# Linear attention in node blocks with its denominators as extra columns, inputs kept in DRAM, and relation sums at the head of an edge turn

### What does this kernel compute?

```python
xn = layernorm(x)
# linear attention
q, k, v = elu(xn @ Wq.T) + 1, elu(xn @ Wk.T) + 1, xn @ Wv.T           # by head
D_inv = 1 / maximum(einsum('bhnd,bhd->bhn', q, k.sum(axis=2)), 1e-6)
context = einsum('bhnd,bhne->bhde', k, v)
mix = (einsum('bhnd,bhde->bhne', q, context) * D_inv[..., None]) @ Wproj.T + bproj
# graph attention
h_all = einsum('nf,rof->rno', xn, W)
scores = leaky(h_src @ attn_src + h_dst @ attn_dst)                    # by edge type
w = exp(scores - maximum(segment_max(scores, dst), 0)[dst])
gnn = segment_sum(h_src * w / (segment_sum(w, dst) + 1e-12)[dst], dst)
x = x + gnn + mix
x = x + ffn(layernorm(x))
```

### Which lines change?

The transposed input of a block goes to a DRAM tensor and comes back in chunks of 512 nodes (`xq`). The linear stage goes by blocks of 128 nodes: queries as stationary operand, context and key sums side by side in `ctxk` (four extra columns for the four heads of a half), then a scaling by the reciprocal of 8 columns, two transposes, and the projection, with a lag of one and two blocks. The first six blocks of the block stage are peeled, and the first group's one-hots and the break sums are put among them. `arena2` is zeroed early. In an edge turn the relation sums move from between sends 12 and 13 of the turn before to the turn's head, the message one-hots are made in the turn itself in two buffers instead of three, `weigh(1)` moves ahead of the scores, and the loop covers six turns instead of three.

```diff
@@ SyncE
             def store_rows(b, s):
+                sp.wait_ge(S("xnT_ready"), b + 1)
+                sp.dma_start(xnT_d.ap()[ds(b * P, P), :], xnT[:, s, :, :]...).then_inc(S("xnT_stored"), 16)
...
             store_rows(FULL, 0)
+            def load_xq(qn):
+                if qn >= 2:
+                    sp.wait_ge(S("q_ps"), (qn - 1) * FC)
+                for j in range(min(4, NB - qn * 4)):
+                    b = qn * 4 + j
+                    sp.dma_start(xq[qn % 2][:, :, j * P:(j + 1) * P], xnT_d.ap()[b * P:(b + 1) * P, :]...).then_inc(S(f"xq_here{qn % 2}"), 16)
+            sp.wait_ge(S("xnT_stored"), 16 * NB)
+            load_xq(0)
+            sp.wait_ge(S("kv_ps"), NB)
+            load_xq(1)
+            load_dst(1)
+            for qn in range(2, NCH):
+                load_xq(qn)
@@ GpSimd
+            pool.wait_ge(S("brk_taken"), -(-NSG // 3))
+            g.memset(arena2[:, :], 0.0).then_inc(S("acc_zeroed"), 1)
             pool.wait_ge(S("xnT_ps"), NB)
...
-            for g_ in range(2):
-                gather(g_)
-            pool.wait_ge(S("q_ps"), FC * (NCH + 1))
-            g.memset(arena2[:, :], 0.0).then_inc(S("acc_zeroed"), 1)
-            for g_ in range(2, NSG):
+            for g_ in range(NSG):
                 gather(g_)
@@ ScalarE
+            for b in range(PEEL):
+                block_work(b, b % 2)
+                if b == 0: square_dst(0)
+                if b == 1: dst_one_hots(0)
+                if b == 2: square(0, 0, 0, SG // 2)
+                if b == 3: square(0, 0, SG // 2, SG)
+                if b == 4: one_hots(0, 0)
...
+            def elu_parts(qn):
+                for c in range(FC):
+                    act.wait_ge(S("q_ps"), qn * FC + c + 1)
+                    s_.activation(qT[:, qn % 2, c, 0:width(qn)], pb[c][:, 0:width(qn)], ACT.Relu).then_inc(S("qrelu_ready"), 1)
+                    act.wait_ge(S("q_ready"), qn * FC + c)
+                    s_.activation(q_exp[:, 0:width(qn)], pb[c][:, 0:width(qn)], ACT.Exp).then_inc(S("qexp_ready"), 1)
+            def take_turned(b):
+                act.wait_ge(S("attT_ps"), b + 1)
+                s_.activation(attT_lin[:, b % 2, :, :]..., pb[4 + b % 2][:, 0:FC * P], ACT.Copy).then_inc(S("attT_ready"), 1)
...
+            for b in range(NB):
+                if b % 4 == 0 and b // 4 + 1 < NCH:
+                    elu_parts(b // 4 + 1)
+                take_turned(b)
@@ ScalarE, turn
-                if more:
-                    square(n + 1, (u + 2) % 3, 0, 6)
+                so = (u + 1) % 2
+                if messages:
+                    square(n, so, 0, 4)
...
-                    square(n + 1, (u + 2) % 3, 12, SG)
-                    one_hots(n + 1, (u + 2) % 3)
+                if messages:
+                    square(n, so, 12, SG)
+                    one_hots(n, so)
                 act.wait_ge(S("fac_ps"), n + 1)
@@ TensorE, turn
+                sum_relations(n)
                 pe.wait_ge(S("asrc_ready"), n + 1)
...
-                send(11, 13)
-                if more:
-                    sum_relations(n + 1)
-                send(13, 16)
+                send(11, 16)
@@ TensorE, linear stage (queries as before, from xq)
+            def attend(b):
+                m, at = last_block(b), b % 4 * P
+                pe.wait_ge(S("q_ready"), (b // 4 + 1) * FC)
+                if b >= 2:
+                    pe.wait_ge(S("att_scaled"), b - 1)
+                for c in range(FC):
+                    ins = mm(pb[2 + b % 2][0:m, c * (P + 4):(c + 1) * (P + 4)], qT[:, b // 4 % 2, c, at:at + m], ctxk[:, c, :], start=True, stop=True)
+                ins.then_inc(S("att_ps"), 1)
+            def turn_over(b):      # waits att_scaled(b), attT_ready(b - 2); two transposes to pb[4 + b % 2]
+            def project(b):        # waits attT_ready(b), lin_added(b - 2); two matmuls to pb[6 + b % 2]
...
+            for b in range(NB + 2):
+                if b < NB:
+                    if b % 4 == 0 and b // 4 + 1 < NCH:
+                        queries(b // 4 + 1)
+                    attend(b)
+                if 1 <= b <= NB:
+                    turn_over(b - 1)
+                if b >= 2:
+                    project(b - 2)
@@ VectorE
             def block_work(b, s):
-                dve.wait_ge(S("xnT_ready"), b + 1)
-                cp(xnT_all[:, :, ds(b * P, P)], xnT[:, s, :, :]).then_inc(S("xnT_kept"), 1)
...
+            def scale_att(b):
+                m, s = last_block(b), b % 2
+                dve.wait_ge(S("att_ps"), b + 1)
+                parts = pb[2 + s][0:m, 0:FC * (P + 4)].rearrange("p (c k) -> p c k", c=FC)
+                own.link(ts(den_lin[0:m, s, :, :], parts[:, :, P:P + 4], 1e-6, None, ALU.max))
+                own.link(v.reciprocal(den_lin[0:m, s, :, :], den_lin[0:m, s, :, :]))
+                tt(att_lin[0:m, s, :]..., parts[:, :, 0:P]..., den_lin[0:m, s, :, :]..., ALU.mult).then_inc(S("att_scaled"), 1)
+            def add_lin(b):
+                dve.wait_ge(S("lin_ps"), b + 1)
+                tt(x_sb[0:m, b, :], x_sb[0:m, b, :], pb[6 + b % 2][0:m, 0:F], ALU.add).then_inc(S("lin_added"), 1)
+            elu(0)
+            for b in range(NB + 2):
+                if b < NB:
+                    scale_att(b)
+                    if b % 4 == 1 and b // 4 + 1 < NCH:
+                        elu(b // 4 + 1)
+                if b >= 2:
+                    add_lin(b - 2)
@@ VectorE, turn
                     rescale()
+                    weigh(1)
...
-                if messages:
-                    weigh(1)
                 add(0, 3)
```

More of the change, by code:

```diff
@@ L167, in build @@
         spare = sb("spare", [P, 2048])
-        oh = [t.rearrange("p (t d) -> p t d", t=SG) for t in (weights[:, 0:2048], weights[:, 2048:4096], spare[:, :])]
+        oh = [t.rearrange("p (t d) -> p t d", t=SG) for t in (weights[:, 0:2048], spare[:, :])]
         nat = weights[:, 0:2048]
@@ L176, in build @@
         wx_nat, wfx = nat[:, 0:1024].rearrange("p (c k) -> p c k", c=FC), nat[:, 1024:2048].rearrange("p (c k) -> p c k", c=FC)
+        xq = [t.rearrange("p (c n) -> p c n", c=FC) for t in (spare[:, 1024:2048], weights[:, 2560:3584])]
         wout = weights[:, 2560:3584].rearrange("p (c k) -> p c k", k=F)
@@ L194, in build @@
         vones = mixing([P, 2, FC, P + 1])
-        ctx_bd = sb("ctx_bd", [P, FC, P])
-        ks_bd = sb("ks_bd", [P, FC, P])
+        ctxk = sb("ctxk", [P, FC, P + 4])
         ctx_sb = sb("ctx_sb", [P, FC, P + 1])
[L198 to L205, removed]
+        spread = mixing([P, 1024])
+        qT = work[:, 0:2048].rearrange("p (s c n) -> p s c n", s=2, c=FC)
+        q_exp = work[:, 4900:5412]
+        att_lin = sb("att_lin", [P, 2, FC * P])
+        attT_lin = sb("attT_lin", [P, 2, FC, P])
+        den_lin = sb("den_lin", [P, 2, FC, 4])
         bproj_r, bout_r = kphi[0:1, 0, :], kphi[0:1, 1, :]
-        iota_i = qT0[:, 0, :].bitcast(I32)
-        spread = attT[:, :, :].rearrange("p c n -> p (c n)")
+        iota_i = kmin[:, :, :].rearrange("p s f -> p (s f)").bitcast(I32)
         SLOTS = 18
-        LOOPS = (NSG - 3) // 3
+        LOOPS = (NSG - 3) // 6
         idle = sb("idle", [P, 2])
-        ohT = edging([P, SG, P])
         sel = edging([P, R, SG, H])
@@ L286, in build @@
         DVE_BLOCKS = 16
-        NCH = FULL * P // 512
+        PEEL = 6
+        NCH = -(-NB // 4)
+        last_block = lambda b: TAIL if b == NB - 1 else P
+        width = lambda qn: min(512, N - qn * 512)
         block = ctx.enter_context(nc.Block())
@@ L342, in _ @@
             tiled = lambda name: a[name].rearrange("(c p) k -> p c k", p=P)
[L344 to L351, removed]
+            load_dst(2)
+            sp.wait_ge(S("lin_added"), NB + 2)
             sp.wait_ge(S("slice2_zeroed"), 1)
@@ L404, in _ @@
             own.link(g.memset(tile_row[:, :, C_BLK + 1], 0.0))
-            own.link(g.memset(ctx_bd[:, :, :], 0.0))
-            own.link(g.memset(ks_bd[:, :, :], 0.0))
+            own.link(g.memset(ctxk[:, :, :], 0.0))
             own.link(g.memset(vones[:, :, :, P:P + 1], 1.0))
@@ L511, in take_transposes @@
                 act.wait_ge(S("xnT_ps"), b + 1)
+                if not isinstance(b, int) or b >= 2:
+                    act.wait_ge(S("xnT_stored"), (b - 1) * 16)
                 s_.activation(xnT[:, s, :, :].rearrange("p c n -> p (c n)"), pb[s][:, 0:FC * P], ACT.Copy).then_inc(S("xnT_ready"), 1)
@@ L532, in _ @@
             take_transposes(0, 0)
[L533 to L549, removed]
             def square(n, so, t0, t1):
                 if t0 == 0:
-                    act.wait_ge(S("msg_ps"), (n + 1) * SG)
+                    act.wait_ge(S("msg_ps"), (n + 2) * SG)
                 for t in range(t0, t1):
@@ L559, in one_hots @@
                 s_.activation(oh[so], oh[so], ACT.Relu, bias=ones[:, 0:1], scale=-1.0).then_inc(S("oh_ready"), 1)
[L561 to L573, removed]
             def square_dst(n):
@@ L582, in dst_one_hots @@
```

(183 more changed lines are left out.)

67 lines of the change are left out of this document (31 added, 36 removed).

### What did one profiled run look like?

One profiled execution on the slowest core, in us unless ns is written; L12 is line 12 of the kernel. 1 busy time (PEld: TensorE's weight loads), 2 busy tenths in 40 slices (PEclk: granted clock), 3 DMA queues, 4 the chain that ended last, 5 costly groups with the idle time before them and its releaser, 6 DMA issues.

```text
span 1208.1 us, 17903 instructions
## 1 busy us (share of the span) xinstructions
PE 986.6 (82%) x4694; PEld 731.8 (61%) x4695; DVE 761.3 (63%) x1614; ACT 581.4 (48%) x1344; POOL 486.0 (40%) x515
## 2 busy tenths in 40 slices
PE   3999999999697697887777787777777737998798
PEld 2877777777354575665656565656566412433587
DVE  3622222224699267878888877878788885777233
ACT  2234343432323366666666656666665015774143
POOL 3100000003474207777777767777775051333000
PEclk9799999999798669899999989999999868999599
DMA  8122222222331315445454545454552100000011
GB/s 263 47 108 107 107 107 107 107 107 108 102 103 36 117 37 180 140 148 158 141 178 138 177 125 177 141 174 141 157 162 78 35 18 0 0 0 1 1 52 54
DMA packets 42400, 125.10 MB, mean 104 GB/s; under 512 B 9731, under 2 KB 21249, under 8 KB 35842
## 3 DMA queue, kind: packets, MB, share of 16 engines
q0 software_dynamic: 20288, 57.31, 17.2%
q1 hardware_dynamic: 18366, 64.28, 13.7%
q10 hardware_dynamic: 3716, 3.15, 0.8%
HBM read 93.16 MB, written 31.55 MB: 103 GB/s over the span
## 4 chain that ended last, share of the span: by engine, by line
PE 57%; DVE 25%; issue 6%; ACT 5%; DVEq 4%; POOL 2%; SPq 1%; DMA 0%; ACTq 0%; POOLq 0%
PE bank L801 15%; PE bank L895 10%; DVE arena L1260 5%; PE bank L866 5%; PE bank L880 4%; PE bank L1057 4%; PE bank L790 3%; DVE work L1220 3%; DVE arena L1251 3%; DVE work L1182 3%; DVE work L1229 2%; DVEq L51 2%; PE bank L977 2%; PE bank L984 2%; ACT work L670 2%
## 5 line engine op out<-in xcount | busy, mean ns | idle before, releaser
L441 POOL DMA_INDIRECT arena<-table,idxT x416 | 400.0, 961 | 200.8 <-issue 116.4
L1260 DVE TENSOR_TENSOR arena<-arena,bank 128x264 f32 x416 | 177.8, 427 | 73.0 <-PE bank L895 59.9
L895 PE MATMUL bank<-arena,weights 128*128 128x264 f32 x576 | 165.7, 422 | 40.1 <-DVE arena L1260 25.2
L801 PE MATMUL bank<-arena,spare 128*128 128x264 f32 x800 | 190.2, 392 | 7.1 <-ACT arena L527 7.1
L801 PEld LDWEIGHTS bank<-arena,spare 128*128 128x128 f32 x800 | 149.6, 192 | 31.2 <-ACT arena L527 7.5
L895 PEld LDWEIGHTS bank<-arena,weights 128*128 128x128 f32 x576 | 104.3, 201 | 63.5 <-DVE arena L1260 30.1
L866 PE MATMUL bank<-adst,work 128*128 x832 | 112.1, 293 | 18.4 <-issue 18.4
L1154 DVE COPY arena<-bank 128x264 f32<-128x264 f32 x100 | 43.2, 432 | 131.6 <-PE bank L801 131.6
L1251 DVE TENSOR_TENSOR arena<-arena,bank 128x1024 f32<-128x1024 f32 x104 | 124.8, 1202 | 1.7 <-ACT arena L624 1.1
L866 PEld LDWEIGHTS bank<-adst,work 128*128 128x128 f32 x832 | 108.0, 210 | 27.1 <-issue 26.1
L429 POOL TENSOR_TENSOR x_sb<-x_sb,bproj_b 128x6400 f32<-128x6400 f32 x1 | 13.7, 13698 | 253.8 <-PE bank L783 253.8
(11 more groups left out here) (268 smaller groups left out, 1512.4 us busy)
## 6 DMA issues: line engine op xcount, KB each, us to landing
dst_bc<-dstl SPq DMA_DIRECT2D x26, 1024.0 KB, 5.3
table<-arena SPq DMA_DIRECT2D x25, 1056.0 KB, 3.9
arena<-table,idxT POOLq DMA_INDIRECT x416
x_sb<-in_x SPq DMA_DIRECT2D x1, 3072.0 KB
out<-spare SPq DMA_DIRECT2D x24, 128.0 KB
arena<-in_L_gnn_W ACTq DMA_DIRECT2D x1, 2048.0 KB
tiles<-arena SPq DMA_DIRECT2D x1, 1032.0 KB, 5.8
weights<-in_L_mix_Wkv ACTq DMA_DIRECT2D x1, 512.0 KB
```

The source lines that it names most:

```text
L441: g.indirect_dma_start(rows[:, g_ % 3, t, :], None, table_rows, bass.IndirectOffsetOnAxis(idxT[:, k:k + 1].bitcast(U32), 0)).then_inc(S(f" ...
L801: ins = mm(pb[2 + r % 2][:, 0:ROW], xnT[:, s, c, :], w_t[:, c, r, :], start=(c == 0), stop=(c == FC - 1))
L895: mm(sums[(u * SG + t) % 3][:, 0:ROW], oh[mo][:, t, :], rows[:, slot, t, :], start=True, stop=True).then_inc(S("msg_ps"), 1)
L1260: tt(at, at, sums[(u * SG + t) % 3][:, 0:ROW], ALU.add).wait_op(S("acc_added"), added_before, "sem-ge").then_inc(S("acc_added"), 1)
```

### What were the times without the change?

| | before |
|---|---|
| median of 3 runs | 1208.58 us (1207.26 to 1211.95) |
| the profiled execution | 1210.42 us, span 1208.1 us |
| TensorE (PE) busy | 986.6 us, 82% |
| VectorE (DVE) busy | 761.3 us, 63% |
| ScalarE (ACT) busy | 581.4 us, 48% |
| GpSimd (POOL) busy | 486.0 us, 40% |
| block stage | about 130 to 315 us |
| linear stage | about 315 to 402 us |
| edge stage with its prologue | about 402 to 970 us |

### What did the forecast say?

It took TensorE to bound the block stage, VectorE's reciprocals the linear stage (TensorE close behind) and VectorE an edge turn. 10 - 6 + 0 + 9 + 32 = 45 us off 1208.6 gave 1164 us, between 1136 and 1196.

### Did it help?

Slower: a run takes 2.5% more time than it did.

The changed kernel takes 1238.68 us (median of 4 runs, 1234.54 to 1245.2) against 1208.88 us for the kernel before: a ratio of 1.0247, with a 95% interval of 1.0208 to 1.0285. It is slower by 30 us. The profiled execution took 1237.08 us, with a span of 1234.3 us.

A forecast was written before the change was run, and what follows sets the result against it.

The forecast's parts named there:

- Block stage: Near its end the 10.00 us copy goes, taking back 10 us; one-hots and break sums among the first blocks cost 6 us.
- Linear stage: Reciprocals shrink to eight columns but TensorE's work hardly falls: about 10.8 us per four blocks as before, no net change.
- Prologue of the edge stage: Ahead of the turns, first destination one-hots leave the chain, scores fall from 7.10 to 3.5 us, handover shortens: 9 us.
- Edge turns: Relation sums at the turn's head end VectorE's idling for sends: 1.3 us off each of 25 turns, 32 us.
- The way to slower that it named: Linear-stage chain costs 5 us a block, adding 48 us, and same-turn one-hots eat the turns' gain: about 1225 us; slower 0.07.

### Why was the prediction wrong?

It said 1164 us, 45 us faster; the kernel takes 1238.7 us, 30 us slower. Point by point:

- *Block stage, 10 us back from the copy and 6 us paid for the one-hots among the first blocks, so 4 us.* Right, in both parts: from the fifth block on to the last but one the context matmuls start 5.5 us later (300.2 against 294.7 us for the latter), and from there to the end of the stage it takes 9.8 us less, so that the end moved from 315.1 to 310.7 us.
- *Linear stage, no net change, since TensorE's work hardly falls and the inputs come back from DRAM.* Right in the sum, 87.4 against 87.9 us, and in the pace, 10.7 us for four blocks against 10.3 to 11.0 us before. The rest cancelled by luck: waits of 9.36 us for DRAM and 5.38 us for the context copies made the start 13.6 us longer, up to the third chunk's queries, and the end, from the last queries on, got 13.4 us shorter, where TensorE had waited 2.81, 3.79 and 1.84 us for VectorE behind its reciprocals.
- *Prologue of the edge stage, 9 us.* Right: 16.9 became 7.8 us.
- *Edge turns, 1.3 us less in each of 25 turns, because VectorE no longer idles 1.79 us behind the relation sums.* This step failed. VectorE's idle time did go, to 0.40 us, and a turn at full clock takes 18.2 to 19.2 us instead of 20.4. But the sum took TensorE's durations at full clock for granted, and in a turn whose clock fell VectorE again waits 1.69 us for the sends. The 25 turns took 40.2 us more, not 32 us less. With the clock held by useless matmuls they took 20.9 us less: the loop's returns and GpSimd's gathers (20.0 us a group), neither of them in the sum, stand against the rest of the 32 us.
- *The way to slower that it named, block steps that don't overlap and one-hots in the same turn.* Not what happened: the blocks took 10.7 us per four, and with both moves in the turn undone and the same-turn one-hots kept, ordinary turns took 20.3 to 20.5 us, as before. Its 1225 us does not add up either: 48 us more, the 13 us of the other terms and no gain in the turns make about 1244 us.

The main cause of the slowdown is TensorE's clock. `weigh(1)`, 1.2 us of VectorE in which it scales a quarter of a group's messages, now stands ahead of the scan that TensorE waits for, and the sends that used to break up that wait are already done, so TensorE's idle time is bunched: 1.07 and 0.81 us within 2.3 us. Behind such gaps the clock falls to 1.2 GHz, in 17 of the 24 turns that follow the first, for 7 to 17 us, where it fell in four before; its mean from 440 to 900 us fell from 0.97 to 0.78. At half rate the destination scores take 3.52 instead of 1.90 us, TensorE becomes the bound, and a turn with 14 us of low clock takes 24.1 us. That the clock is the cause is shown: five useless matmuls a turn in the two gaps, with all else unchanged, brought the clock back to 0.97, the turns from 554.9 to 493.8 us, and the kernel to 1172.05 us, 66.6 us faster than the changed kernel and 8 us from the forecast. Putting `weigh(1)` alone back behind the scan gave 39 us (1199.5 us); putting the relation sums alone back cost 12.6 us more (1251.2 us). So the first of these moves did the harm, and the second was worth having. Both lower the clock (its mean over the execution was 0.91 with both undone, 0.89 with either made, 0.86 with both), but the sums' move takes 1.6 us off a turn at full clock and `weigh(1)` ahead of the scan only 0.25 us. That it is the bunching that drops the clock is an inference: two turns with the same two gaps, one from 652.92 and one from 740.50 us, went either way, and why stays open.

A smaller part is the loop: at its two returns VectorE stands still for 4.37 and 3.96 us. In the kernel with both moves undone, where little else is left, each return cost 10 us with the fall of the clock that follows. A packet of the instruction queue begins 1.9 to 2.0 us before the end of every such stall, so VectorE probably waits for its instructions; that was not tried. How much of the slowdown it is in the changed kernel, where the clock falls anyway, the runs do not tell apart.

### What carries over to other kernels?

Moving work of another engine ahead of what TensorE waits for can cost far more than its own length if TensorE's clock falls behind the longer wait: read the granted clock by turn, not only the waits, and price a new order at both clocks. A turn with several idle times of about a microsecond can sit close to the edge, as here; matmuls that do nothing, put in the gap, are a cheap test of it and here the best version measured. Judge the parts of a reordering one by one, since one may hide what another is worth. Look also for what binds next (here GpSimd's 20.0 us of gathers a group), and for instruction packets at the returns of a loop that was made longer.

### What did the runs show of the hardware?

- In four turns running the clock fell with no idle time over 1.08 us at the turn's head: gaps of 1.07 and 0.81 us, with 0.38 us of work between, were each followed by a fall. Four gaps of 0.58 to 0.81 us with sends between them were not. But the same gaps of 1.07 and 0.80 us in another turn, and 1.38 and 0.81 us in a third, passed without a fall; and with gaps of 0.34 and 0.80 us (`weigh(1)` behind the scan) it fell right behind them in some turns and held there in others.
- A float32 matmul group at half rate took 3.52 us against 1.90 at full rate, and a microsecond at half rate cost about a third of a microsecond of the turns (61.1 us of turns for 174 us at half rate).
- At the returns of a loop of six turns VectorE was idle for 3.3 to 5.0 us without a releaser in the profile; the loop of three turns showed no idle time without a releaser over 1 us. In all twelve stalls of the six kernels with the longer loop, an 8 KB packet of the instruction queue q14 begins 1.9 to 2.0 us before VectorE goes on; from 500 to 860 us that queue moved 18 packets in the changed kernel and 3 in the one before.
- GpSimd issued a row gather every 1.25 us (0.95 us each and 0.30 us between), 20.0 us for the 16 of a group.
